# Four buffers in place of two for the scaled rows that a scatter-add reads, in a graph network's neighbour passes

## The edit

`z` gets J = 4 buffers and four semaphores `z_out`; the tile with index s uses buffer s mod 4 in place of s mod 2. The scaling of tile s therefore waits for the scatter of tile s - 4, not s - 2. The two PSUM buffers `pz` stay two. At the end of a pass SP waits for all four semaphores.

```diff
-        z = w.sb("z", [PT, 2, D])
+        z = w.sb("z", [PT, J, D])
...
-        z_out = [w.sem(f"z_out{i}") for i in range(2)]
+        z_out = [w.sem(f"z_out{i}") for i in range(J)]
...
-            for r in range(2):
-                sp.wait_ge(z_out[r], 8 * T)
+            for r in range(J):
+                sp.wait_ge(z_out[r], 16 * (T // J))
...
-                n, q = s, j % 2
+                n, q = s, j
                 if ok(n):
                     pool.wait_ge(z_done, n + 1)
                     pool.indirect_dma_start(out=k.ps[l][:, :], in_offset=None, in_=z[:, q, :], compute_op=ALU.add,
...
-                    need(act, z_out[q], 16 * ((s - q) // 2))
-                    act.activation(z[:, q, :], pz[q][0:PT, :], ACT.Identity, scale=k.rdeg[:, s:s + 1]).then_inc(z_done, 1)
+                    need(act, z_out[j], 16 * ((s - j) // J))
+                    act.activation(z[:, j, :], pz[q][0:PT, :], ACT.Identity, scale=k.rdeg[:, s:s + 1]).then_inc(z_done, 1)
```

## What the kernel has to compute

```python
deg = jnp.maximum(jax.ops.segment_sum(jnp.ones_like(dst, dtype=x.dtype), dst, num_segments=n), 1.0)[:, None]
h = x                                   # the normalized input
for l in range(3):
    h_neigh = jax.ops.segment_sum(h[src], dst, num_segments=n) / deg
    rst = h @ W_self[l] + h_neigh @ W_neigh[l] + b[l]
    rst = jax.nn.relu(rst)
    nrm = jnp.sqrt(jnp.sum(rst * rst, axis=-1, keepdims=True))
    h = rst / jnp.maximum(nrm, 1e-12)
```

## The kernel as it stood

| what | value |
|---|---|
| median of three runs | 2834.71 us (2828.86 to 2834.98) |
| profiled execution, its own time | 2843.36 us |
| profiled execution, span | 2841.5 us |
| TensorE clock granted, mean over the span | 0.959 of full speed |
| busy over the span: PE, DVE, ACT, POOL | 91%, 61%, 37%, 41% |
| stretch of the first neighbour pass, 1216 to 1352 us: PE busy, clock granted | 88.52 of 136 us, 0.81 |
| stretch of the second, 1636 to 1750 us: PE busy, clock granted | 82.62 of 114 us, 0.86 |

### Its profile

One profiled execution on the slowest core, in us unless ns is written; L12 is line 12 of the kernel. 1 busy time (PEld: TensorE's weight loads), 2 busy tenths in 40 slices (PEclk: granted clock), 3 DMA queues, 4 the chain that ended last, 5 costly groups with the idle time before them and its releaser, 6 DMA issues. The chain is left out here.

```text
span 2841.5 us, 46597 instructions
## 1 busy us (share of the span) xinstructions
PE 2572.4 (91%) x13418; PEld 2146.4 (76%) x13418; DVE 1735.1 (61%) x4108; ACT 1055.3 (37%) x2000; POOL 1159.1 (41%) x1423
## 2 busy tenths in 40 slices
PE   6999999999999999776999786999784999999998
PEld 5888888888888888654788664888663877877776
DVE  4555455554545454354555453555455999999996
ACT  2232323232332323232344332444234555555553
POOL 3343444334433534253222352222445655555551
PEclk9999999999999999888999897999896999999999
DMA  4222212321132112353777654777545344434431
GB/s 137 59 75 87 70 58 65 94 72 58 58 101 73 58 58 87 74 124 61 233 238 238 203 94 116 238 238 239 143 73 134 124 124 123 130 122 132 127 117 51
DMA packets 147022, 334.18 MB, mean 118 GB/s; under 512 B 61815, under 2 KB 61879, under 8 KB 144191
## 3 DMA queue, kind: packets, MB, share of 16 engines
q1 hardware_dynamic: 107264, 302.24, 35.1%
q0 software_dynamic: 39680, 31.02, 6.3%
HBM read 153.69 MB, written 179.25 MB: 117 GB/s over the span
## 5 line engine op out<-in xcount | busy, mean ns | idle before, releaser
L558 DVE SCALAR_TENSOR_TENSOR a_ztl<-a_ring,a_zb,a_zth 128x500 fp32r<-128x500 f32 x160 | 116.4, 738 | 348.6 <-ACT a_zth L471 348.6
L87 PE MATMUL l_pp<-w_self_h,l_hth 128*125 128x512 f32 x640 | 266.8, 417 | 0.4 <-DVE l_htl L870 0.3
L89 PE MATMUL a_ring<-a_xth,a_w_lo 128*128 128x500 f32 x640 | 254.3, 397 | 0.0
L87 PE MATMUL a_ring<-a_xth,a_w_hi 128*128 128x500 f32 x640 | 249.6, 390 | 4.2 <-issue 4.2
L89 PE MATMUL l_pp<-w_self_h,l_htl 128*125 128x512 f32 x640 | 253.3, 396 | 0.0
L88 PE MATMUL l_pp<-w_self_l,l_hth 128*125 128x512 f32 x640 | 252.8, 395 | 0.0
L88 PE MATMUL a_ring<-a_xtl,a_w_hi 128*128 128x500 f32 x640 | 249.3, 389 | 0.0
L875 DVE TENSOR_TENSOR l_pout<-l_pp,bias 125x512 f32<-125x512 f32 x160 | 110.7, 692 | 213.2 <-PE l_pp L89 213.2
L493 ACT ACTIVATE a_gz<-a_ring 125x256 f32<-125x256 f32 x320 | 122.1, 382 | 302.0 <-PE a_ring L89 301.8
L887 ACT ACTIVATE l_h<-l_pin,l_rnorm 125x512 f32<-125x512 f32 x160 | 115.8, 723 | 263.4 <-POOL l_rnorm L850 263.4
L848 POOL TENSOR_SCALAR l_floor<-l_ss 125x1 f32<-125x1 f32 x160 | 38.3, 239 | 393.8 <-DVE l_junk L862 393.8
(11 more groups left out here) (232 smaller groups left out, 7699.9 us busy)
## 6 DMA issues: line engine op xcount, KB each, us to landing
l_pin<-kept_p SPq DMA_DIRECT2D x80, 448.0 KB
kept_h<-l_h SPq DMA_DIRECT2D x80, 448.0 KB
kept_p<-l_pout SPq DMA_DIRECT2D x80, 448.0 KB
a_x<-in_x SPq DMA_DIRECT2D x20, 896.0 KB
kept_h<-a_xn SPq DMA_DIRECT2D x40, 448.0 KB
kept_p<-a_pout SPq DMA_DIRECT2D x40, 448.0 KB
kept_phi_q<-a_phq SPq DMA_DIRECT2D x40, 448.0 KB
d_pin<-kept_p SPq DMA_DIRECT2D x40, 448.0 KB
```

Of the source, the lines that this page charges most:

```text
L87: pe.matmul(out, a_hi, b_hi, start=first, stop=False)
L89: return pe.matmul(out, a_lo, b_hi, start=False, stop=last)
L558: dve.scalar_tensor_tensor(zt[1][:, m, :], ring[m][:, 0:GT], zb[:, i, m:m + 1], zt[0][:, m, :].bitcast(F32), ALU.add, ALU.subtract).then_i ...
```

## On the chip

New time over old: 0.9748, so faster.

The changed kernel takes 2761.82 us (2758.73 to 2769.09), against 2834.85 us for the kernel before in the same comparison: ratio 0.9748, 95% interval 0.9723 to 0.9773. That is 73 us less. The prediction was 2783 us with a range of 2769 to 2803 us, so the direction was right and the gain was larger than any that the range allowed.

What follows compares the result with a forecast made beforehand. The prediction took the scatter wait as the bound, then POOL and PE: 10 x 3.97 + 9 x 3.73 = 73.3 us a pass, 60 us less in three, about 52 net of the clock allowance; 2783 us, range 2769 to 2803.

Steps and rivals of the forecast that it cites:

- which wait bounds the pass: Neighbour passes: ACT's scaling waits for the scatter two tiles earlier, 53 of 60 times, 165.3 us; four buffers should remove it.
- PE as the next floor: Neighbour passes, behind the scatter wait: PE needs 3.73 us a tile at full clock, charged for nine tiles a pass.
- POOL charged as a floor: First ten tiles of a neighbour pass: POOL issues a scatter and a gather, 3.97 us a tile together.
- the allowance for the clock: Neighbour passes: PE needs more than 3.73 us a tile at lower clock; 2 to 3 us a pass left for it.
- the first pass taken for all three: Neighbour passes: the first pass's 93.3 us falls to 73.3 us, 20 us less a pass, 60 us in three.
- scatters that hold each other up in flight: Scatter queue, shared with gathers: landings slow, tiles stay at 4.9 us, time 2836 us; chance of within 0.2% was 0.03.

## Looking back

### Why the gain was larger than predicted

**The main cause.** The wait of ACT's scaling for the scatter two tiles back set the tile time of the neighbour passes, and four buffers took that wait away. ACT's scaling may overwrite a buffer only when the scatter that read it has landed. The scatter starts about 1 us after its scaling and lands 8.8 us later, so a buffer is bound for some 9.8 us. With two buffers that allows a tile every 4.9 us, which is what the trace had: 281.7 us for 57 intervals, 4.94 us each. With four buffers that limit is half as large, and PE, which needs 3.66 us a tile at full clock, sets the time: 208.5 us for 57 intervals. The difference is 73.2 us and the measured one 73.0 us. With four buffers and the wait left at the scatter two tiles back, the kernel took as long as before (ratio 1.0004), which shows that the wait and nothing else of the change is the cause.

**Right: which wait bounds the pass, and that it would go.** The prediction read the wait for the scatter as the one that ends last, in 53 of 60 scalings, and put it on the path. Taking a third of the W_neigh product away from the kernel with two buffers changed its time by a ratio of 0.9991 (0.9976 to 1.0006): how much PE has to do had no part in it that can be measured.

**Right: PE as the next floor.** The prediction took PE's 3.73 us a tile, as the next limit, from the one interval before the buffers ran out. The intervals after are 3.67 and 3.73 us in turn and 2.79 us for the last, 3.66 us on average; that made 4 us more gain in the three passes than its 3.73 us.

**Wrong: POOL charged as a floor.** The prediction took 3.97 us a tile for the first ten tiles, since POOL issues a scatter and a gather for each, and so kept back 10 x (3.97 - 3.73) = 2.4 us a pass, 7 us in all. The size was about right: POOL took 3.84 us for most of these tiles and 3.9 to 4.0 us on average, as a few issues were slow. The step that failed is to put it on the path: the tiles came every 3.7 us all the same. POOL's surplus went into a lag between a scaling and its scatter, in the first pass from 1.0 us at the first tile to 4.0 us at the tenth, which four buffers hold without a wait; the tiles without gathers let POOL catch up. A slower engine behind a queue of free buffers is a floor only once they are used up. With three buffers they were at times, by this lag and by scatters that took up to 11.1 us to land: 20 scalings waited for scatters again and the three passes took 4.9 us more. With four buffers and a third of PE's W_neigh product left out they were too: POOL needed 3.8 to 4.2 us a tile against PE's 3.2 us, fell up to 8.0 us behind, and from the ninth or tenth tile on the scalings waited for scatters.

**Wrong: the allowance for the clock.** The prediction took 8 us off the gain for stretches at the lower clock, because a window of 10 us in the kernel before was granted 0.66. In those stretches of before, W_neigh's matmuls start 0.43 us apart where they start 0.23 us apart otherwise, the 1.2 and the 2.4 GHz level; one such stretch came right behind 2.0 us in which PE stood idle, waiting for DVE's part of the next tile's split, which follows ACT's part, and that stood behind a scaling that had waited for its scatter. After the change PE has no such idle time, and the granted clock is 1.00 in all three passes from first to last scaling. With the wait two tiles back put into the changed kernel, PE's idle time and a clock of 0.91 to 0.93 came back together. The low clock was a consequence of the wait, and no time had to be kept back for it. It had cost nothing before either, by the run with two buffers and less work for PE: the clock fell to 0.81 to 0.84 there and the time stayed. The Trainium skill, "TensorE: Matmul & The Clock Gate", in "Part 1: The HAM clock gate", says that the array's default is the throttled state and that activity releases it to 2.4 GHz. These traces agree, with 0.81 to 0.84 where PE had least to do and waited longest, 0.91 to 0.94 in the kernel before, and 1.00 without gaps.

**Wrong by little: the first pass taken for all three.** The prediction multiplied the first pass's 93.3 us by three. The other two had 0.8 and 1.0 us more before, 2 us in all. With 7 us for POOL, 8 for the clock and 4 for the interval this makes the 21 us between the predicted gain of 52 us and the measured 73 us.

**The rival that did not happen.** The prediction named scatters that hold each other up in flight, for no gain. Their landing went from 8.8 to 9.2 us in the median, with more of them in flight, and no scaling waited for one with four buffers. Whether the 0.4 us is such a hold-up, no run separates.

**A semaphore for each buffer.** The change gives each of the four buffers a semaphore of its own. The Trainium skill, "DMA: Bandwidth & Descriptors", in "Why a DMA increments its semaphore by 16 and not by 1", asks for one semaphore per slot in flight, since two DMAs that share one can fill each other's count. The change is in line with that; no run here shows what a shared one would do.

### What to carry to other kernels

Where a buffer is read by a long transfer, count the buffers by latency over pace: from the write of the buffer to the landing, divided by the tile time that the next limit allows, and one more where the issuing engine lags behind in part of the loop. Here 9.8 us by 3.7 us gave 2.7, three buffers brought 68 of 73 us by the traces, and the fourth took up POOL's lag and the slowest scatters. Don't add up a slower engine's whole period as a floor while free buffers are left, and don't carry over a low clock that idle time had caused, when the change removes that idle time.

### What the runs showed of the hardware

- The granted clock of TensorE, as the mean of a pass, was lower where PE stood idle for longer: 0.81 to 0.84 with PE idle for 23 to 27 of 93 to 95 us, 0.91 to 0.94 with 14 to 19 of 94 to 97 us, 0.93 to 0.97 with 9 to 11 of 67 to 71 us (four buffers, less work for PE), 1.00 with 0.7 to 1.2 of 71 us.
- An indirect scatter-add of 125 rows of 2 KB took 8.1 us at least and up to 12.7 us to land in these runs, and the median rose only from 8.7 or 8.8 to 9.2 us when one was issued every 3.6 or 3.7 us rather than every 4.9 us.
- POOL's issue of such a scatter, 2.00 us for most, took over 2.2 us in 1 of 60 cases in the kernel before (2.37 us), in 7 with four buffers (2.45 to 2.69 us) and in 18 with four buffers and less work for PE (2.24 to 2.37 us). What lengthens it stays open; no run here separates it.
